# GpSimd spaces its row gathers with a memset of its own in place of waits on other engines

**Trace summary.** How to read it: one execution, slowest core, us unless ns; L and a number is a source line. 1 busy time by engine, 2 the same in 40 slices (tenths; PEclk the granted TensorE clock), 3 DMA queues, 4 the chain that set the end, 5 groups by cost and what they waited for, 6 DMA issues and landing times. The chain is left out here.

```text
span 6654.9 us, 159851 instructions
## 1 busy us (share of the span) xinstructions
PE 5382.8 (81%) x49582; PEld 3551.0 (53%) x49582; DVE 4416.5 (66%) x13500; ACT 2280.9 (34%) x5686; POOL 3152.4 (47%) x3144
## 2 busy tenths in 40 slices
PE   4577877788777878875599699998899997699995
PEld 2344544454444545544477466665466665466663
DVE  7455555555555555558799677776577776677776
ACT  3222222222222222223344233333533333433332
POOL 2455555555555555555200055554255553455552
PEclk9655555555555555565677699999999999899997
DMA  4433333333333333333333433333433333533335
GB/s 139 122 90 90 89 88 92 90 91 90 91 92 90 91 91 90 91 89 109 113 94 92 120 105 107 103 103 95 135 105 107 104 103 97 171 103 103 105 105 152
DMA packets 541998, 688.37 MB, mean 103 GB/s; under 512 B 217072, under 2 KB 427905, under 8 KB 541722
## 3 DMA queue, kind: packets, MB, share of 16 engines
q0 software_dynamic: 140208, 338.71, 18.3%
q1 hardware_dynamic: 401692, 348.45, 17.6%
HBM read 619.25 MB, written 67.52 MB: 103 GB/s over the span
## 5 line engine op out<-in xcount | busy, mean ns | idle before, releaser
L744 POOL DMA_INDIRECT at_kv<-kv_tab,at_idx x1568 | 1606.6, 1025 | 1171.3 <-issue 485.9
L2254 ACT ACTIVATE ag_msg<-ag_pair 128x768 bf16<-128x768 f32 x1200 | 927.8, 809 | 1584.9 <-PE ag_pair L2184 1120.6
L2193 PE MATMUL ag_sum<-ag_hot,ag_msg 128*128 128x240 bf16 x10800 | 1304.3, 267 | 92.6 <-issue 74.3
L2193 PEld LDWEIGHTS ag_sum<-ag_hot,ag_msg 128*128 128x128 bf16 x10800 | 973.0, 98 | 474.5 <-issue 394.3
L2068 POOL DMA_INDIRECT ag_spill<-g_tab,ag_idx x600 | 583.1, 972 | 1226.8 <-DMA ag_idx<-spill_tab 578.5
L2123 DVE CAST ag_msg<-ag_pair 128x768 bf16<-128x768 f32 x600 | 573.5, 956 | 587.9 <-PE ag_pair L2184 284.2
L2075 POOL DMA_INDIRECT ag_spill<-g_tab,ag_idx x750 | 726.9, 969 | 460.9 <-issue 178.8
L2184 PE MATMUL ag_pair<-xs,ag_pick 128*32 128x384 bf16 x14400 | 810.7, 331 | 138.0 <-issue 79.2
L2106 DVE TENSOR_SCALAR ag_hot<-iota_win,ag_node 128x240 bf16<-128x240 bf16 x4350 | 903.0, 291 | 0.0
L2184 PEld LDWEIGHTS ag_pair<-xs,ag_pick 128*32 128x32 bf16 x14400 | 306.5, 95 | 448.4 <-issue 276.4
L799 DVE TENSOR_REDUCE at_ml<-at_ps_bc 128x4 f32<-128x512 f32 x392 | 252.9, 687 | 366.5 <-PE at_ps_bc L999 223.0
(11 more groups left out here) (330 smaller groups left out, 8834.5 us busy)
## 6 DMA issues: line engine op xcount, KB each, us to landing
ag_pick<-slot_tab SPq DMA_DIRECT2D x150, 768.0 KB
rk_hi_bc<-hi_tab SPq DMA_DIRECT2D x50, 896.0 KB
at_attr<-attr SPq DMA_DIRECT2D x196, 128.0 KB
at_qd<-q_tab SPq DMA_DIRECT2D x1568, 12.0 KB
at_kv<-kv_tab,at_idx POOLq DMA_INDIRECT x1568
ag_spill<-g_tab,ag_idx POOLq DMA_INDIRECT x1350
tr_dv<-dinv_tab SPq DMA_DIRECT2D x72, 256.0 KB
g_tab<-xs SPq DMA_DIRECT2D x48, 384.0 KB
```

What stands on the lines that cost most here:

```text
L744: nc.gpsimd.indirect_dma_start(kv[:, s.slot, ch, :], None, env["kv_tab"], bass.IndirectOffsetOnAxis(ap=idx[:, s.slot, ch:ch + 1], axis=0)) ...
L2193: last = nc.tensor.matmul(sum_ps[k][:, 0:WIN], row[:, part * DIM:(part + 1) * DIM], hot[:, k, ch, :], start=first and part == 0, stop=end ...
L2254: nc.scalar.activation(msg[:, p % 4, :, :], pair_ps[p % 3][:, :, 0:3 * DIM], ACT.Copy).then_inc(copied[p], 1)
```

**Starting point.**

| what | value |
|---|---|
| median of three runs | 6659.61 us |
| the profiled execution | 6656.62 us |
| its span in the trace | 6654.9 us |
| TensorE busy | 5382.8 us (81%) |
| VectorE busy | 4416.5 us (66%) |
| ScalarE busy | 2280.9 us (34%) |
| GpSimd busy | 3152.4 us (47%) |
| the gathers' DMA queue | 140208 packets, 338.71 MB, 18.3% of 16 engines |

**Reference program.**

```python
# attention layer (8 heads of 16)
q, k, v = (x @ W.T for W in (Wq, Wk, Wv))
scores = einsum(q[dst], k[src]) / 4 + edge_attr @ We.T
alpha  = softmax of scores over the edges with the same dst
out    = segment_sum(v[src] * alpha, dst)
# each of three graph convolutions, with a batch norm behind it
h   = x @ W
out = segment_sum(h[src] * norm[:, None], dst) + b
```

**Modification.** A constant, a tile and a semaphore are added in each of the two stages. Behind each gather GpSimd writes zeros to a strip of 8 partitions by 320 floats that nothing reads, and the next gather waits for that strip. The waits of single gathers for VectorE and for TensorE are gone. Those for the indices and for free slots stay (`idx_in`, `msg_made`, `tail_summed`, `summed`).

```diff
+REST = 320
...
+        rest = tile("rest", [HEADS, REST])
...
+        rested = sem("rested")
...
-                def pace(s, ch):
-                    if ch == 0:
-                        s.freed(pool, bc_read[0], 3)
-                    if ch == 1:
-                        s.freed(pool, md_made, 3)
-                    if ch == 2:
-                        s.freed(pool, prod_made, 2)
-                    if ch == 3:
-                        s.freed(pool, near_read, 3)
-                    if ch == 4:
-                        s.freed(pool, qk_made, 2)
-                    if ch == 5:
-                        s.freed(pool, m_kept, 3)
-                    if ch == 6 and not (isinstance(s.n, int) and s.n < 4):
-                        pool.wait_ge(added, 2 * (s.nth - 4))
-                    if ch == 7:
-                        s.freed(pool, msg_made, 3)
-
                 def gather(s):
                     pool.wait_ge(idx_in[s.slot], 16 * s.use)
                     s.freed(pool, msg_made, SLOTS)
                     for ch in range(C):
-                        pace(s, ch)
+                        if not (isinstance(s.n, int) and s.n * C + ch == 0):
+                            pool.wait_ge(rested, C * s.nth - (C - ch))
                         alone(pool)
                         nc.gpsimd.indirect_dma_start(
                             kv[:, s.slot, ch, :], None, env["kv_tab"],
                             bass.IndirectOffsetOnAxis(ap=idx[:, s.slot, ch:ch + 1], axis=0)
                         ).then_inc(kv_in[s.slot][ch], 16)
+                        nc.gpsimd.memset(rest[:, :], 0.0).then_inc(rested, 1)
...
                 for o in range(TAIL_C):
-                    s.freed(pool, picked[(1, 2, 3, 5)[o]], 1)
+                    if not (isinstance(s.n, int) and s.n + o == 0):
+                        pool.wait_ge(rested, GATHER_C * s.nth - (GATHER_C - o))
                     alone(pool)
...
+                    nc.gpsimd.memset(rest[:, :], 0.0).then_inc(rested, 1)
                 s.freed(pool, summed, 2)
                 for o in range(TAIL_C, GATHER_C):
-                    s.freed(pool, picked[(6, 7, 8, 10, 11)[o - TAIL_C]], 1)
+                    if not (isinstance(s.n, int) and s.n + o == 0):
+                        pool.wait_ge(rested, GATHER_C * s.nth - (GATHER_C - o))
                     alone(pool)
...
+                    nc.gpsimd.memset(rest[:, :], 0.0).then_inc(rested, 1)
```

More of the change, by code:

```diff
@@ L2000, in aggregate @@
         copied = [sem(f"copied{k}") for k in range(PAIRS)]
-        summed, added, tail_made, tail_summed = (sem(s) for s in ("summed", "added", "tail_made", "tail_summed"))
+        summed, added, tail_made, tail_summed, rested = (sem(s) for s in ("summed", "added", "tail_made", "tail_summed",
+                                                                          "rested"))
         (late_in, late_row_in, late_hot_made, late_to_made, late_summed, late_done, late_set, late_moved) = (
```

**Estimate beforehand.** The prediction took a chain round VectorE, TensorE and ScalarE, not GpSimd, to bound the kernel. Of 430 us at most it counted on about a quarter, 100 us off, and forecast 6560 us, range 6370 to 6730 us.

**Effect.** Change in run time: +16.2%.

The changed kernel takes 7736.98 us (median of eight runs, 7735.44 to 7741.88) against 6660.81 us for the kernel before in the same runs: 1.1619 times as long, 95% interval 1.1606 to 1.1631, or 1076 us more.

A forecast was written before the change was run, and what follows sets the result against it.

The forecast's parts named there:

- GpSimd becomes nearly full but not the bound: Attention and sums: eight gathers take 13.5 us, under a block's 14.4 us; nine take 14.7 us, under a span's 16.4 us.
- The prediction's slower case: Both stages: at 1.95 us a gather, GpSimd sets 15.6 us a block, 17.6 us a span; 415 us more; slower, chance 0.30.
- The rows stay early enough: Gathered rows in both stages: they still arrive in time, since slots allow a block or a span of lead.
- The theory behind the hoped gain: Chain of VectorE, TensorE and ScalarE: bunched gathers hold it up, spread ones less; about 100 us gained; faster, chance 0.57.
- the 430 us: Most to gain if the gaps went altogether: 0.9 us off 196 blocks and 1.7 us off 150 spans.

**Why the prediction was wrong.**

It said that GpSimd does not bound the kernel before. That was right: there GpSimd idled for 1171.3 us between the gathers of attention, and VectorE's products waited for gathered rows only twice, 13.5 us in all.

It made a gather's new cycle 1.69 us in attention and 1.63 us in the sums, of the gather, the old gap of 0.30 us and a memset of 0.36 us, and concluded that "GpSimd becomes nearly full but not the bound". This is the step that failed. Gather and memset were sized well, 1.02 and 0.354 us in attention. The gap was not: from the end of a strip's memset to the gather that waits for it, it is 0.77 us and not 0.30 us. When the gather was made to wait for the memset before the last one instead, the gap fell to 0.16 us with the same memsets, so the wait for what GpSimd had just written cost 0.61 us each time. The cycle was 2.08 us, 2.17 us in the mean of attention with one long gather a block: 17.4 us for a block's eight gathers, where a block before took 14.4 us. The time of a block was therefore GpSimd's.

The main cause of the 1076 us is this cycle: the memset and the wait for it, on each of 2918 gathers. It is shown by two runs. With the old waits for VectorE and TensorE put back, so that only the memset and its wait differ from the kernel before, the kernel took 7728.7 us against 6568.95 us: they cost 1160 us by themselves, and in the changed kernel the loss of the old waits costs nothing that can be seen. And with the strip that the memset writes cut from 320 to 16 elements a partition and all else of the change kept the kernel took 6900.6 us, 828 us less than 7728.7 us, for a cycle of 1.82 us.

The prediction's slower case was the right one and only too small. It priced a cycle of 1.95 us at about 7075 us. The same sum with the measured cycle, 17.4 less 14.4 us on 196 blocks and about 19.3 less 16.4 us on 150 spans (2.15 us a gather in the mean of the sums), gives 588 + 435 = 1023 us, near the 1071 us by which the span grew. What it lacked was a reason to make that case the likely one: the gap between two gathers was read from a stretch in which no gather waited for anything fresh, and was carried to one in which each does.

"The rows stay early enough" fell with it: once GpSimd is the slowest, any lead of a slot is used up, and VectorE waited 1072.5 us for rows.

The theory behind the hoped gain was that gathers close behind one another hold up the other engines. It is borne out in kernels without the old waits for VectorE and TensorE. With these waits gone and no memset either, eight gathers 1.25 us apart, the kernel took 8385.4 us against 6568.95 us for the kernel before. With memsets whose wait is moved one back, a longer strip alone, a cycle of 1.47 in place of 1.26 us, brought it from 8552.9 to 7118.95 us. For the kernel before, the trace only fits the theory: VectorE's operation that adds the bias to the scores (L793) waited more than 1 us 97 times between 300 and 3000 us, and 84 of these waits ended 1.35 to 1.75 us after the end of the last gather ahead of them. The wait of 3.33 us that ends at 1025.64 us is one; the last gather ahead of it ended at 1024.05 us:

```profile
1023.11 0.94 POOL L744 DMA_INDIRECT at_kv<-kv_tab,at_idx  x1 [0.30 <-issue]
```

How much of the 430 us could be won there no run shows: every kernel that was tried with a memset was slower than the kernel before. Of the cycles tried without the old waits, 1.82 us was the best at 6900.6 us, still 332 us over the kernel before; one between 1.47 and 1.82 us was not tried, nor the old waits with a spacing of less than 2.08 us.

What stays open is how the gathers hold the others up. With gathers 1.25 us apart the waits ended at the end of some gather, not only of the last (136 of 150); at 1.47 us they ended elsewhere, most of them 0.25 to 0.55 us behind a gather's end (114 of 171). What is held the trace does not show, since TensorE's ends are modelled.

**What to carry to other kernels.**

An engine that paces itself pays for its own wait. Price the cycle with the gap behind a wait for a result just written, taken from a row where one stands, not with the gap of a stretch that waits for nothing. Compare it with the time of one round of the loop before anything else. Where a wait looks like mere ordering, take it away alone and look: here the gathers' waits for VectorE and TensorE were worth 1816 us (8385.4 less 6568.95), though in the kernel before they show only as idle time of GpSimd, such as 371.4 us until VectorE's operation on `aux`. If a memset is wanted as a spacer, a wait for the one before the last lets its length and not the wait's latency set the pace; no kernel that was tried with a memset was faster than the one before.

**What the runs showed of the hardware.**

With gathers 1.25 to 1.26 us apart, VectorE's subtraction from the scores waited up to 6.2 us (at 1.25) and 7.8 us (at 1.26) for TensorE's product; in one block at 1.26 us no engine but GpSimd started anything for about 7.5 us, until 1.6 us after the last gather had ended. At 1.47 us the same wait was at most 3.4 us. The amount of data is not the difference, since the gathers moved 338.71 MB in each of these kernels and in the kernel before; and over that block's 7.5 us the DMA engines were busy for a share of 0.36, against 0.33 in attention before (400 to 2900 us).

A gather on GpSimd that waits for its own memset starts 0.77 us after the memset's end, whether the memset took 0.10 or 0.35 us. One that waits for the memset before that starts 0.16 us after the last memset's end, or 0.20 us with the shorter one.

In the changed kernel between 300 and 2800 us, all 144 gathers that started while VectorE multiplied the messages (1.22 us, two operands in SBUF) took 1.39 to 1.71 us, and none of the other 1007 took more than 0.97 us. The gather that started at 1008.28 us, with the multiplication running until 1008.85 us, took 1.40 us. The other way round nothing is seen: with a strip of 16 elements 169 gathers were under way when the multiplication began, and they took 0.95 or 0.96 us. The Trainium skill's page "GPSIMD Engine Reference" says under "Key points" that GpSimd shares its SBUF interfaces with VectorE and that instructions of VectorE with two SBUF inputs contend; this trace agrees where the gather starts second, with about 0.45 us for the gather at 1008.28 us.
